# Attention and low-rank experts on one core: the experts' weights asked for at another place, the bias of the logits on VectorE, the denominators at other half units

### What does this kernel compute?

```python
x = L0_attn_x
x = _layernorm(x + attn(x, wq, wk, wv, wo))      # softmax(q k^T) v per head, then @ wo.T, no scale
logits = x_flat @ Wr.T + br                      # 8 logits per token
probs = softmax(logits)
expert_idx, expert_weight = argmax(probs), max(probs)
h = einsum('nd,erd->ner', x_flat, A)
y = einsum('ner,eor->neo', h, B) / 64
out = y[expert_idx] * expert_weight
x = _layernorm(x + out)
```

### What was edited?

- The weights of the experts, A and B of 1 MB each in wide_f, are issued on the SP queue at h = 1 of a batch's second slot, where before they were issued at h = 24 of its first. The row maxima of a slot (stack<-mrow) are issued at h = 27 of the slot before it.
- The bias of the logits is no longer added by a product of a row of ones with one row of br. DVE adds br, which stands on all partitions, to the logits in PSUM and writes the sum beside them; the maxima, the comparison and the exponential read the sum. The exponential of the logits (softmax_sum) moves in ACT's order.
- The denominators of a slot are made at h = 11 or 3 of the next slot (den_at), where before it was 10 or 6. P V products stand in odd halves. DVE copies the denominators after its other pieces of that half. What hangs on den_at (spreading over partitions, reciprocal, store, load, normalisation) moves along.

```diff
--- before.py
+++ after.py
@@ -177,7 +177,8 @@
 
     def den_at(s):
 
-        return 10 if not tail(s - 1) and (second(s) != second(s - 1) or s % PAIRS == 2) else 6
+
+        return 11 if not tail(s - 1) and (second(s) != second(s - 1) or s % PAIRS == 2) else 3
 
 
     def blocks(s, k):
@@ -234,6 +235,14 @@
                     NORMS.append(group)
                     for m in range(group[1]):
                         NORM[kind, KB * batch + group[0] + m] = len(NORMS) - 1
+
+
+    LOGITS = {}
+    for half, done in ENDS.items():
+        s, h = divmod(half + 1, HALVES)
+        for kind, n in done:
+            if kind == "lg":
+                LOGITS.setdefault(half + (1 if s and h == den_at(s) else 2), []).append(n)
 
     def ends(half, kind):
         return [n for k, n in ENDS.get(half, ()) if k == kind]
@@ -278,7 +287,7 @@
         mhalf, mone, eps_s, settle = sb("mhalf", [128, 2]), sb("mone", [128, 2]), sb("eps_s", [128, 2]), sb("settle", [128, 1])
         stats, mv = sb("stats", [128, KB, 6]), sb("mv", [128, KB, 2])
         ve, nmean, rstd, nmr = sb("ve", [128, 2]), sb("nmean", [128, 2]), sb("rstd", [128, KB]), sb("nmr", [128, KB])
-        lmax, nlmax, one_row = sb("lmax", [128, 1]), sb("nlmax", [128, 1]), sb("one_row", [1, 128])
+        lmax, nlmax = sb("lmax", [128, 1]), sb("nlmax", [128, 1])
         lexp, lsum, lrec = sb("lexp", [128, E]), sb("lsum", [128, 2]), sb("lrec", [128, 4])
         eq, eqm = sb("eq", [128, E]), sb("eqm", [128, 1])
 
@@ -306,7 +315,7 @@
         part_ready, part_added, o_ready, o_added = sem("part_ready"), sem("part_added"), sem("o_ready"), sem("o_added")
         stats_done, mv_done, dev_step, nmr_done = sem("stats_done"), sem("mv_done"), sem("dev_step"), sem("nmr_done")
         y_done, t1_ready, yT_done = sem("y_done"), sem("t1_ready"), sem("yT_done")
-        lg_ready, eq_done, h_ready = sem("lg_ready"), sem("eq_done"), sem("h_ready")
+        lg_ready, bias_done, eq_done, h_ready = sem("lg_ready"), sem("bias_done"), sem("eq_done"), sem("h_ready")
         lmax_done, lexp_done, eqm_done, lrec_done, hm_done = (sem(n) for n in ("lmax_done", "lexp_done", "eqm_done", "lrec_done", "hm_done"))
         t2_ready, hmT_done, z_ready, z_added = sem("t2_ready"), sem("hmT_done"), sem("z_ready"), sem("z_added")
         out_done, out_stored = sem("out_done"), sem("out_stored")
@@ -368,7 +377,7 @@
                 return (add_done, last_added)[k % 2], (ADDS_BEFORE[p] if k % 2 == 0 else 0) + max(k // 2, 1)
             return add_done, ADDS_BEFORE[p] + (k if k < 2 else k - 2) + 1
 
-        CONSTS = 4 + 4 + E
+        CONSTS = 4 + 3 + E
 
         block = ctx.enter_context(nc.Block())
 
@@ -530,7 +539,7 @@
                     load_x(*LOAD_X[half])
                 if h == 2 and p == 1 and b + 1 == B:
                     load_res(b)
-                if h == 24 and p == 0 and b:
+                if h == 1 and p == 1 and b:
                     load_ab(b)
                 if h == 2 and p == 7 and 0 < b < B - 1:
                     load_wv(b + 1)
@@ -726,8 +735,8 @@
                 if n == 0:
                     pe.wait_ge(tail_loaded, 32)
                 for kt in range(KT):
-                    pe.matmul(bank[:, 0:E], yT[:, 128 * kt:128 * kt + 128], wr_s[:, kt, :], start=(kt == 0), stop=False)
-                pe.matmul(bank[:, 0:E], one_row[:, :], br_s[0:1, :], start=False, stop=True).then_inc(lg_ready, 1)
+                    done = pe.matmul(bank[:, 0:E], yT[:, 128 * kt:128 * kt + 128], wr_s[:, kt, :], start=(kt == 0), stop=(kt == KT - 1))
+                done.then_inc(lg_ready, 1)
 
             def h(n, kt, bank):
                 if kt == 0:
@@ -933,7 +942,7 @@
                 act.wait_ge(eq_done, n + 1)
                 if n > 1:
                     act.wait_ge(lrec_done, n - 1)
-                act.activation(lexp[:, :], bank[:, 0:E], ACT.Exp, bias=nlmax[:, :], accum_out=lsum[:, n % 2:n % 2 + 1]).then_inc(lexp_done, 1)
+                act.activation(lexp[:, :], bank[:, E:2 * E], ACT.Exp, bias=nlmax[:, :], accum_out=lsum[:, n % 2:n % 2 + 1]).then_inc(lexp_done, 1)
 
             def layer_norm(kind, n):
                 b, t = divmod(n, KB)
@@ -973,6 +982,8 @@
                 exp(unit, c)
                 if half % HALVES == MAX_AT and s < LAST:
                     copy_max(s + 1)
+                for n in LOGITS.get(half, ()):
+                    softmax_sum(n, BANK["lg", n])
                 if c == 1 and k == 1 and s:
                     copy_out(s - 1)
                 for kind, n in ENDS.get(half, ()):
@@ -986,8 +997,6 @@
                         copy_hmT(n, BANK[kind, n])
                 if half in X_HIGH:
                     x_high(*X_HIGH[half])
-                for n in ends(half - 2, "lg"):
-                    softmax_sum(n, BANK["lg", n])
                 for kind, late in (("o", 7), ("z", 11)):
                     for m in range(2):
                         for n in ends(half - late + m, kind):
@@ -1134,14 +1143,18 @@
             def largest_logit(n, bank):
 
                 dve.wait_ge(lg_ready, n + 1)
+                if n == 0:
+                    dve.wait_ge(tail_loaded, 32)
+                dve.tensor_tensor(bank[:, E:2 * E], bank[:, 0:E], br_s[:, :], ALU.add).then_inc(bias_done, 1)
+                dve.wait_ge(bias_done, n + 1)
                 if n:
                     dve.wait_ge(lexp_done, n)
-                dve.tensor_reduce(nlmax[:, :], bank[:, 0:E], AX.X, ALU.max, negate=True).then_inc(lmax_done, 1)
-                dve.tensor_reduce(lmax[:, :], bank[:, 0:E], AX.X, ALU.max).then_inc(lmax_done, 1)
+                dve.tensor_reduce(nlmax[:, :], bank[:, E:2 * E], AX.X, ALU.max, negate=True).then_inc(lmax_done, 1)
+                dve.tensor_reduce(lmax[:, :], bank[:, E:2 * E], AX.X, ALU.max).then_inc(lmax_done, 1)
                 dve.wait_ge(lmax_done, 2 * n + 2)
                 if n:
                     dve.wait_ge(hm_done, n)
-                dve.scalar_tensor_tensor(out=eq[:, :], in0=bank[:, 0:E], scalar=lmax[:, :], in1=rank[:, :],
+                dve.scalar_tensor_tensor(out=eq[:, :], in0=bank[:, E:2 * E], scalar=lmax[:, :], in1=rank[:, :],
                                          op0=ALU.is_ge, op1=ALU.mult).then_inc(eq_done, 1)
                 dve.wait_ge(eq_done, n + 1)
                 dve.tensor_reduce(eqm[:, :], eq[:, :], AX.X, ALU.max).then_inc(eqm_done, 1)
@@ -1165,7 +1178,6 @@
             dve.memset(stack0[3 * HD:KS, :, 0, :].bitcast(f32), 1.0).then_inc(const_ready, 1)
             dve.memset(stack1[3 * HD:KS, :, 0, :].bitcast(f32), 1.0).then_inc(const_ready, 1)
             dve.memset(ones[:, :], 1.0).then_inc(const_ready, 1)
-            dve.memset(one_row[:, :], 1.0).then_inc(const_ready, 1)
             for e in range(E):
                 dve.memset(rank[:, e:e + 1], float(E - e)).then_inc(const_ready, 1)
             dve.wait_ge(const_ready, CONSTS)
@@ -1199,8 +1211,6 @@
                     max_item(g)
                 if h == MAX_AT and s < LAST:
                     max_lo(s + 1)
-                if s and h == den_at(s):
-                    copy_den(s - 1)
                 if half in X_LOW and X_LOW[half][0] == 1:
                     x_low_passed(*X_LOW[half])
                 for kind, n in ENDS.get(half - 1, ()):
@@ -1217,6 +1227,8 @@
                         largest_logit(n, bank)
                     elif kind == "h":
                         masked(n, bank)
+                if s and h == den_at(s):
+                    copy_den(s - 1)
                 for n in ends(half - 3, "lg"):
                     inverse_sum(n)
                 if s and h == den_at(s) + 3:
```

### Where does the old version spend its time?

The page is one execution under the profiler, slowest core; times in us unless marked ns, Lnnn a source line. Parts: engine busy times, 40 slices in busy tenths (PEclk is TensorE's granted clock), DMA queues, the critical chain, the costliest instruction groups (busy, mean ns, idle before and its releaser), DMA issues.

```text
span 1548.6 us, 20627 instructions
## 1 busy us (share of the span) xinstructions
PE 1497.6 (97%) x6936; PEld 869.7 (56%) x6936; DVE 928.6 (60%) x1691; ACT 776.4 (50%) x1421; POOL 1159.3 (75%) x654
## 2 busy tenths in 40 slices
PE   6999999999799999999999999999999999999998
PEld 5755556666455656556655655555655555554354
DVE  6756667665365655655566555566556666554633
ACT  3455656555354454545546445545555555445232
POOL 0367879999598777877889987778988898879401
PEclk9999999999899999999999999999999999999999
DMA  7354635554321322327342323315523222211001
GB/s 223 104 141 151 202 88 142 148 159 141 103 71 48 96 84 76 116 70 232 96 129 64 90 69 103 103 55 163 159 83 103 49 49 63 50 34 36 7 14 41
DMA packets 80217, 153.15 MB, mean 99 GB/s; under 512 B 19040, under 2 KB 26224, under 8 KB 79728
## 3 DMA queue, kind: packets, MB, share of 16 engines
q1 hardware_dynamic: 78720, 150.24, 33.6%
q0 software_dynamic: 336, 1.07, 0.2%
q10 hardware_dynamic: 1056, 0.52, 0.1%
HBM read 102.52 MB, written 48.49 MB: 98 GB/s over the span
## 4 chain that ended last, share of the span: by engine, by line
PE 89%; DVE 4%; issue 2%; DMA 2%; ACT 1%; POOL 1%; SPq 0%; POOLq 0%; ACTq 0%
PE w L670 16%; PE sc L801 15%; PE pv L813 15%; PE mx L791 15%; PE w L749 6%; PE w L736 6%; PE w L705 6%; PE mx L764 2%; DVE mxc L1020 2%; PE mx L729 1%; PE w L713 1%; PE mx L749 1%; DMA xT_s_f<-xT 1%; PE mx L721 1%; DMA stack<-mrow 1%
## 5 line engine op out<-in xcount | busy, mean ns | idle before, releaser
L1020 DVE TENSOR_REDUCE mxc<-mx 128x1 f32<-128x512 f32 x1024 | 685.0, 686 | 495.7 <-PE mx L791 493.3
L894 ACT ACTIVATE P<-sc 128x512 f32<-128x512 f32 x1024 | 598.7, 597 | 559.4 <-PE sc L801 528.1
L581 POOL TENSOR_TENSOR Psum<-Psum,P 128x1024 f32<-128x1024 f32 x296 | 695.9, 2380 | 30.0 <-ACT P L894 27.6
L801 PE MATMUL sc<-stack 98*128 98x512 f32 x1024 | 542.7, 532 | 13.6 <-DMA stack<-mrow 10.5
L791 PE MATMUL mx<-stack 96*128 96x512 f32 x1024 | 407.2, 403 | 5.2 <-ACT lexp L936 1.9
L801 PEld LDWEIGHTS sc<-stack 98*128 98x128 f32 x1024 | 194.6, 190 | 149.7 <-issue 82.7
L791 PEld LDWEIGHTS mx<-stack 96*128 96x128 f32 x1024 | 196.1, 192 | 119.3 <-issue 68.0
L813 PE MATMUL pv<-P,V 128*32 128x512 f32 x2048 | 250.3, 607 | 0.0
L578 POOL TENSOR_TENSOR Psum<-P 128x1024 f32<-128x1024 f32 x50 | 118.3, 2382 | 142.0 <-PE mx L764 112.5
L670 PE MATMUL w<-xT_s,wqk_s 128*128 128x512 f32 x624 | 198.1, 408 | 10.3 <-DVE xT_s L1037 10.3
L670 PEld LDWEIGHTS w<-xT_s,wqk_s 128*128 128x128 f32 x624 | 115.9, 191 | 73.0 <-issue 49.3
(11 more groups left out here) (149 smaller groups left out, 1074.5 us busy)
## 6 DMA issues: line engine op xcount, KB each, us to landing
stack<-qk_parts SPq DMA_DIRECT2D x186, 256.0 KB, 4.3
qk_parts<-split SPq DMA_DIRECT2D x64, 512.0 KB, 3.5
wqk_s<-wqk_parts SPq DMA_DIRECT2D x24, 512.0 KB, 4.6
xT_s_f<-xT SPq DMA_DIRECT2D x8, 1024.0 KB, 5.9
den_s<-den_parts SPq DMA_DIRECT2D x124, 64.0 KB, 2.1
r_f<-x SPq DMA_DIRECT2D x3, 2048.0 KB, 10.5
out<-r_f SPq DMA_DIRECT2D x12, 512.0 KB, 3.3
wide<-wv_parts SPq DMA_DIRECT2D x2, 2048.0 KB, 9.6
```

The lines of the kernel that those rows point to most:

```text
L581: pool.tensor_tensor(sums(s)[:, i, :], sums(s)[:, i, :], P[:, unit % NP, :], ALU.add).then_inc(add_done, 1)
L801: pe.matmul(sc[c][:, :], stack(s, i)[0:KS, 0, 128 * kb:128 * kb + 128], stack(s, i)[0:KS, 1, 512 * c:512 * c + 512], start=True, stop=True ...
L894: act.activation(P[:, unit % NP, 512 * c:512 * c + 512], sc[c][:, :], ACT.Exp).then_inc(exp_done, 1)
L1020: dve.tensor_reduce(mxc[:, q % 2, at:at + 1], BANK["max", g][:, :], AX.X, ALU.max).then_inc(mx_done, 1)
```

### How fast was the old version?

| | before |
|---|---|
| median of 3 runs | 1546.88 us (1545.31 to 1547.44) |
| profiled execution | 1550.41 us, span 1548.6 us |
| PE busy | 1497.6 us, 97% |
| DVE busy | 928.6 us, 60% |
| ACT busy | 776.4 us, 50% |
| POOL busy | 1159.3 us, 75% |
| chain that ended last | PE 89%, DVE 4%, issue 2%, DMA 2% |
| PE waits for DMA stack<-mrow at L801 | 10.5 us in 2 waits |

### What happened to the run time?

Change in run time: -0.32%.

The kernel after took 1542.0 us in the median of 12 runs, against 1547.59 us for the kernel before: a ratio of 0.9968, 95% interval 0.9958 to 0.9977. It is faster by 0.3%, where 1.4% had been forecast.

A forecast was written before the change was run, and what follows sets the result against it. PE, 97% busy and 89% of the chain of waits, was taken as the bound: 1546.9 - 10.2 (bias) - 12.8 (weights) - 4 (denominators) + 1 (closing part) + 5 (queue) = about 1526 us; predicted 1525.5, between 1518 and 1533.

The forecast's parts named there:

- The weights: First score product of slot 9: its 9.97 us wait for the maxima and near 2.8 us of half clock go, 12.8 us.
- The bias: PE, all 32 tiles: products of 0.32 us each go, 10.2 us; the closing part may give back about 1 us.
- The queue behind the weights: Slots 9, 17 and 25: DVE's reciprocal waits behind queued loads; 1 to 4 us of PE time each, 5 us in all.
- The saving beside P V products: Denominators beside P V products: each of 31 blocks of 32-column products saves about 0.13 us, some 4 us together.

### Why was the prediction wrong?

**The main cause.** The forecast was 1525.5 us, and the kernel took 1542.0. The kernel works in slots, one for a pair of heads, of 32 halves each, h = 0 to 31, in one fixed order. The step that failed is that denominators put beside P V products would save some 4 us: their new places cost about 17 us, some 12 of them because in slots 7 and 8 PE came to them before POOL (GpSimd) had made its sums. The gain from moving the experts' weights came true, that from the bias in its time and only in part in its working. With the two numbers of den_at put back from 11 and 3 to 10 and 6, and all else as changed, the kernel took 1527.15 us, 0.9857 of the kernel before; as changed it is 0.9968.

**Where these 17 us lie.** At h = 3 of slots 7 and 8 PE waits for the sums of exponentials that POOL makes, 7.48 and 4.63 us, and runs at half clock behind both (0.54 on average from 372 to 378 us). With the denominators of these two slots alone at h = 6 about 12 us came back (1531.16 us, ratio 0.9891). The other way round, with h = 3 kept and POOL given less to add, the slots took 36.9 and 44.8 us instead of 44.9 and 51.1. So it was POOL's work that came late, and the place was too early for it. Of the other 5 us the traces show 3.0 in slot 3 and 1.3 each in slots 17 and 18, against the kernel with all denominators back at h = 10 and 6; savings in other slots stand against them.

**How it could have been read before.** The prediction asked what the place costs on PE, and never when POOL ends. POOL's 75% is an average over the kernel: in slots 5 and 6 of the kernel before it was busy for 35.26 of 35.50 us, 99%. In slots 0 to 3 PE takes the last blocks of the sums itself; from slot 4 on POOL adds all 14, at 2.38 us each 33.3 us, and normalises, two operations of 1.29 us. That makes 35.9 us, where slots 5 and 6 last 35.7. The sign stood in the list of waits as well: at h = 6 the denominators already waited 1.6 us for POOL, once. A step that waits even a little has no slack, and the wait grows by the work that PE did between the two places: before, PE came to the denominators of slot 7 at 329.29 us, after, at 323.18, and POOL was ready at 330.5 to 330.7 us in both. Of these 6.1 us 4.6 are the work between the places, and 1.5 are that PE began the slot earlier. In "TensorE: Matmul & The Clock Gate", the section "HAM oscillation — how this bites in real kernels", the Trainium skill describes a PE that waits for data and then starts its next work at the low clock; the trace agrees, with 1.94 us for the 8 products behind the wait and 1.07 us for the same products before. In "Trainium Architecture — The Big Picture", the section "The five engines, in one table", the Trainium skill puts streaming elementwise work on GpSimd at half the speed of VectorE; the trace agrees where neither is held up by the other, as a sum of 128x1024 took 2.38 us on POOL and, in the last slot, 1.23 us on DVE.

**A wait that feeds on itself.** PE's wait also starves POOL. The score products for its next sums stand behind the denominators in PE's order; POOL was idle for 7.35 us after the wait in slot 7, against 1.38 us before, and slot 8 found it late again. That the first wait made the second was not tested by itself.

**The weights.** The step was: the wait of 9.97 us for the rows of maxima goes, with 2.8 us of half clock behind it, 12.8 us. It held. With that one line moved the kernel took 1532.63 us, 0.9893 of before, 16.6 us less, of which the slots 8 and 9 show 12.7. The mean granted clock rose from 0.987 to 0.993 in those executions, which covers the rest: slots 0, 1, 10 and 19 are 6.2 us shorter there at the higher clock, and slots 0 and 1 lie ahead of anything that the moved line does. That part of the 16.6 us is not the forecast mechanism's.

**The bias.** The step was: 0.32 us for each of 32 tiles come off PE, 10.2 us, and the closing part may give back 1. The time agrees: with the bias alone on DVE the kernel took 1537.58 us, 0.9933 of before, 10.4 us less. The working held in part only. In the twelve slots with such tiles whose granted clock was the same in both traces the gain is 0.19 us a tile, as PE's idle time grew, from 8.2 to 11.9 us over slots 10 to 30, and on top of the moved weights the bias gave 5.5 us (1532.63 to 1527.15). Weights and bias together gave 22 us (0.9857), 5 less than the sum of both alone; the mean clock was 0.990 there and 0.987, 0.993 and 0.990 before, with the weights alone and with the bias alone, so part of each gain alone was the clock's and is not to be had twice.

**The queue behind the weights.** The step was: in slots 9 and 17 DVE's reciprocal waits in order behind a queue of weights and x, some 5 us in all. The direction was right and the size too big for this kernel. DVE waited 1.8 us for the spread denominators in slot 9, and PE 0.6 us for DVE, in the timeline of the kernel after:

```profile
430.02 0.25 DVE L1081 RECIPROCAL spread_s<-spread_s 128x16 f32<-128x16 f32 x1 [1.80 <-DMA spread_s<-den_s]
...
430.88 0.50 PE L800 MATMUL mx<-stack 96*128 96x512 f32 x1 [0.62 <-DVE mxc L1029]
```

Slots 9 and 17 took 45.3 and 46.5 us, against 44.8 and 45.2 with the denominators at h = 6: 1.8 us in all, which is a part of the 17. In slot 17 DVE waited 2.6 us and PE 1.4. The cost is not fixed: with POOL given less to add in slots 4 to 7, the same two slots took 48.8 and 48.6 us, 7.4 more than with h = 6.

**The saving beside P V products.** It was put at 0.13 us a block, and slots 5, 6 and 23, in which PE hardly waits, were shorter by 0.3 to 0.4 us. So the local saving was even undersized. But with the denominators at h = 6 in slots 3, 7, 8, 9 and 17 only, the kernel took 1527.18 us in the median, no better than 1527.15 with all of them back. In slot 7 PE waited 2.7 us for POOL instead of 1.3, at a granted clock of 0.96 instead of 1.00 (40.7 us instead of 37.1), and in slot 18 it stood idle for 1.6 us behind the new place; what it waited for there is open. As the four executions lie between 1524.23 and 1532.68 us, with the clock at 0.992 and 0.987, a saving of 3 or 4 us against the kernel with all of them back is neither shown nor excluded.

### What carries over to other kernels?

Before a step is moved earlier, look up when each of its inputs is ready, in the very stage where it goes: busy shares over the whole kernel hide a stage in which the engine that feeds it is full. A short wait at a step in the trace before is a warning that the step has no slack; moved from h = 6 to h = 3, a wait of 1.6 us became one of 7.5. And an engine with a fixed order stops everything behind such a wait, also the work that would have let the late engine go on.

### What did the runs show of the hardware that was not expected?

- Denominators and P V products together make a long block without score products. In slot 3 of the kernel after, PE waited 1.22 us and ran the 16 denominator products near half speed, and DVE was idle for 3.72 us; the slot took 42.8 us, and 39.8 with the denominators at h = 6. The wait and the clock share the 3.0 us: in the kernel with POOL given less to add, the same wait stood there with the clock at 1.00, and the slot took 41.1 us. Timeline of the kernel after:

```profile
174.49 1.92 PE L773 MATMUL mx<-Psum,ones 128*32 128x512 f32 x8 [1.22 <-DVE mxc L1029]
176.11 2.00 PE L773 MATMUL mx<-P,ones 128*32 128x512 f32 x8
177.82 2.00 PE L822 MATMUL pv<-P,V 128*32 128x512 f32 x16
178.16 0.69 DVE L1070 COPY den_s<-mx 128x512 f32<-128x512 f32 x1 [3.72 <-PE mx L773]
```

- The mean granted clock differs between executions of one and the same kernel. With the denominators at h = 6 in five slots the four executions had 0.987, 0.987, 0.992 and 0.992 and took 1532.68, 1529.79, 1524.23 and 1524.57 us. Such a spread is as large as one of the terms of the sum, so a comparison of two kernels needs the clocks beside the times.
- DVE and POOL held each other up when both made sums of 128x1024. In the last slot DVE makes some of them. Four were begun while POOL was in one: they took 1.44 to 2.88 us and each ended 1.1 us behind POOL's. Two were begun with none of POOL's running and took 1.22 and 1.23 us. The other way round, POOL's sum begun at 1439.55 us, 0.06 us behind one of DVE's, took 3.41 us instead of 2.38. So sums moved from a full POOL to DVE would not simply run side by side with the rest. Timeline of the kernel before:

```profile
1422.42 1.22 DVE L1081 TENSOR_TENSOR xT_s_f<-P 128x1024 f32<-128x1024 f32 x1 [1.42 <-ACT P L894]
1430.15 2.35 POOL L581 TENSOR_TENSOR xT_s_f<-xT_s_f,P 128x1024 f32<-128x1024 f32 x1 [1.61 <-ACT P L894]
1431.43 2.15 DVE L1084 TENSOR_TENSOR xT_s_f<-xT_s_f,P 128x1024 f32<-128x1024 f32 x1 [1.23 <-ACT P L894]
1439.49 1.23 DVE L1084 TENSOR_TENSOR xT_s_f<-xT_s_f,P 128x1024 f32<-128x1024 f32 x1 [1.42 <-ACT P L894]
1439.55 6.72 POOL L581 TENSOR_TENSOR xT_s_f<-xT_s_f,P 128x1024 f32<-128x1024 f32 x2
```
